# One sequence of 2388 steps for five engines, replaced by another sequence of the same steps

## The chip, the cores and the metric

The kernel runs on one core of a Trainium2 chip. The metric is the device time of one execution in microseconds (us). Five engines of the core are used, each with an instruction queue of its own that is worked off in order: TensorE (PE), VectorE (DVE), ScalarE (ACT), GpSimd (POOL) and SyncE (SP), which only issues transfers. They meet through semaphores alone.

## What is computed

A test-time-training memory layer, followed by a layer norm, a mixture of eight experts (one per token) and a second layer norm, on 16 sequences of 512 tokens with 256 features, all in float32:

```python
k, v, q = (causal_dwconv(hidden @ W.T, cw, cb) for W, cw, cb in ...)   # 64 features each
alpha, eta, theta = gates(hidden)                                      # one number per token
for c0 in range(0, S, 128):                                            # chunks, in order
    g = clipped_grad(W_state, k[:, sl], v[:, sl])                      # two-layer MLP memory
    (S_state, W_state), W_t = scan(step, ...)                          # S = eta S - theta g; W = (1 - alpha) W + S
    outs.append(silu(q_t @ W1_t.T) @ W2_t.T)                           # read with the weights of that token
out = rmsnorm(concat(outs) @ Wo.T) * norm_g * (hidden @ gW.T + gb)
x = layernorm(hidden + out)
e = argmax(x @ gate_w.T)                                               # one of 8 experts
x = layernorm(x + x @ expert_w[e].T)
```

## The kernel before

The attention part is cut into 16 **units**: chunk c of four (128 tokens) and group g of four (four sequences), numbered 0 to f in hexadecimal, n = 4c + g. Each unit passes through five stages, written as Python generators; every `yield` ends a **step**. A step is written here with its stage, unit and number counted from 0: pf.21 is the 22nd step of `project` of unit f.

- `project` (p): the projections, convolutions and gates. Step 20 (ACT) writes the gate, 21 (SP) stores it to DRAM in four small transfers, 22 (SP) reads it back as `decay` (512 KB, spread over partitions) and `coef` (two small transfers), 23 (SP) loads the next hidden tile. Steps 24 to 27 make `gt`. Step 28 (ACT) is the Exp and, for every second unit, the Ln of the softplus; 29 (DVE) adds, 30 (PE) sums, 31 (ACT) copies `theta`.
- `respond` (s): step 2 (SP) four transfers of q, 3 and 4 (DVE) the scans `keep_t` and `carry_t` that need `coef`, 5 (SP) stores `carry_t`, 6 (SP) waits for that store and reads it back as `carry`, 7 and 8 (DVE) the scans of 512 columns, 9 to 15 the products.
- `learn` (l): the gradient. Step 2 (DVE) `h`, 3 (PE) its transpose, 17 (POOL) an inverse square root, 19 (DVE) the weighted gradient.
- `retrieve` (r): the reading of the memory and, but for the last chunk, the state update.
- `epilogue` (e): output projection and norms. Step 9 (POOL) adds the residual with one accumulating transfer into `y`, 10 to 13 (DVE) take its statistics, then ACT writes the rows, PE and DVE pick the expert, and the last four steps (39 to 42 in units c to f, 37 to 40 in the others) are POOL's indirect scatters of 128 rows each into `sorted_rows`. The step before them makes the `index`: on DVE (step 38) in units c to f.

The expert part works on 36 **pairs** of tiles of the sorted rows: x0 `load` (SP, one value load and two transfers per pair), x1 `turn` (PE transposes, ACT copies), x2 `multiply` (PE, then DVE statistics and, last, the token numbers), x3 `scale` (ACT square root, DVE), x4 `send` (ACT writes `os`, then POOL issues two indirect transfers to `out`, one a step). x4.1 is pair 0's first output transfer. Which tile belongs to which expert is only known after the routing, in four **tables** (y0, m0, n0, z0) that wait for 12, 14, 15 and 16 units; a table's pairs wait also for these units' scatters. Pair 0's load waits further for the end of `project` of unit f, `theta` (pf.31) included, as the tiles share SBUF with it. w0 loads the expert weights (w0.0, SP, 1 MB in two transfers) and adds twice the identity (w0.1, w0.2, DVE); g0 prepares the gate weights.

What is issued when, on every engine, is one string, `ORDER`: two characters name a generator, and one step of it is issued. Each engine's queue holds its instructions in that order; so a step whose operand is late holds up everything behind it on the same engine, whichever unit that belongs to.

```python
    for i in range(0, len(ORDER), 2):
        next(steps[ORDER[i:i + 2]])
```

Waits are written with the step: `wait(e, names)` makes engine e wait for named results, and leaves the wait out where an earlier one covers it. PSUM banks are handed out in the order of the string (`Slots`, `LateSlots`).

Of the kernel before, what the change touches and what calls it, by code (L numbers as in the profile page):

```python
# [1417 lines left out]


ORDER = (  # L1420
    "p0p0p0p0g0p1p0p0p0p0p0p0p0p0p0p0p0p1p0p0p0p1p0p0p0p1p0p1p0p0p1p1p1p1s0p1p1p1p1p1p1p1p1p1p1p1p0p1l0p0s0p1p1l0p2p0l0p1p1l0"
# [3 lines left out]
    "l2p3s2r1l2s3l3p3p3s2l3p4p3e0s3s3p4l2s2p4p4p4s2r1s2p5l2e0p4r1l3e0p4p4p4e0e0e0r1p4p4p4p4p4p4p4l3p4p3p4p4r0p4e0r1l3s3e0e0l3"
    "r1e0e0p3p4l2r1p4e0l3l3s4l3l3l2p4s2e0l3e0e0r1s4e0l3l3s3r2e0r2l3r0e0s3l3p4e0r2l3s3e0r1l3r2r0e0l4l4e1s3p4s4s4s3e1s3l3l3s4l3"
    "e1e0r2s3r2e1l4e0p5e1e1p5e1p5l4e1p5p5l4e0p5l4p5l4r2e1e0l4e0s3s4p5p5l4p5p5p5p5p5r1e0p5s3p5p5e0s4p5e0e1p5p4p5r1e1p4e1e1e0e1"
    "r2l4p5l4r2l4r3e2p5p4e1s4l4s5l4e2s5p5r2e2r3l4r3e0s4s4r2e1p5s4e1e2l5e1l4r3s5p5p5s4e1s5p6e1e2r2p5p5l4p6s5p6e2e2s4e2p5l5p6r3"
    "p6l4l5s5e2p6s5r3l5p6s4p6p5p6l5p5s4l4l5r3l5p6p6e1p6p6p6p6l4p6p6p6p6p6e1l5e0e1r3e1l5e2r3p6e1e0e1r4e1r2l5e1e1e2r2e2p6p6e2l5"
    "r4l5l5e2r4e3l5s5e3p6e1e2s4e3e2e2r3e2l6e2e3e2s6r4r3s5p6e3l5s5p7e3e3s6s6e3l5s5s5e3r4r4e2e2l6l5e2s5e2r3p7l5p7l5p7l6s5e2s6l6"  # L1430
    "p7e2p7l5l6r4e1p7l6s6e1l6p7p7l6p7e3e1e2e2e1p7e1e2r4e2l6p7s6p9e1p7e1p7e3p7p7p7p7e2p7p7p6p7p6l6s5e3r4l6e3s5l6p7p7r3e1p7l6s6"
    "e3e1p7p7p8p6e1r5e4s6p7e1r3p7e2p7e3r5e4e4s7s7l6r4p7s6e3s7l7l6e3e3e3r5r5e4s7s6s6e3r4l6p8s6e4e4e4e4p8l7e4l6p8p8p8s7e2l6l7r5"
    "p8e2p8e2l7p8p8r5s6e2r5p8s7r4p8e3p8p8p8p8p8p8p8p8p8p7p7l7p8r5l6l7r5e3e3s7l6l7r5s7e3r5e3e2l7e3e2r6l7p8l7e2r4p8s6s6e3r6e4r6"
    "e3s6e3e4s8l7e4l7e3l7l7e4s8e2r4e4p8s7l7s8p8e5r6e2l8e5s7s8s7s7l8e5e4s8l7e3e4e4e4r6e4e4e5e5l7r6r6e3p9e5e5e5p9p9p9l7l7p9e5e3"
    "e4r6p9e3p9s7e3r5p9p9l8p9l7p9p9p9p9e3p9s7e3p9e3p9p9p9p9e4e4r5r6s8p8p9e4l8s7s7l8e4e4r7r5e4e5r7s8e3pal8r7e5p9p8e5p9e3l8e3p8"
    "e5e5p9s9l8r6l8s9p9e5s8e4p9l8l8r7e4p9p9l8e6r6p9s9e5l8s8e5l8s9e6e6s8l8e4e5r7s9s8e6s8r7l8e5l9papbe5l8l8e6e6s8l9pae6pae6papa"
    "papae4s8s9r7e6e5p9e4pas8pal9e4papapapapapapae4e4pae4r6papapae5par7pdl9l9s8l9e5p9e4s9l8pae4e5l8l9l9e4sal9l9e6e5s9r7r7e5e6"
    "r7r6l9r8e5r8e6sapapce5e6e6l9e4pal9e4e5r7r6l9l9e7r8s9par8sas9e6e7e7lae7e6s9s9l9l9s9e6lae6l9e5e6lal9e5r8r8sae6e7e7pbs9pbpb"
    "sapbpbe5pbe7pbe7pbr8l9s9e7e5e5e5lapbsapbpbs9lapbpapbpbe5e5pbpbe5lapbe5pbpblapbpfe6lalae7e6e6e7r8r9pbe6papbpae6pbe7r8lae6"
    "e7pbe6e6pbr9e6e5pbsbsae5r9pbpblae7lar7lar9lae7sasbsbe6r7e8e8sae6lae8e7pbe7e7e7r8salasalbe8sapce7sblbe6e8pcpclae8sar8r9la"  # L1440
    "e8e8sae8pcsasblbpce6pcpcr9r9pbe6pcpce6pce6pcpcpce6r8pcpcpcpcpcpcsbpce7pce7pblblbe7sbpcr9e6e6r9lbe7r9sae7lblbr9lasclae7e7"
    "sblbrae7r8e8rasclblblbe7lbrae9e6e8e8r8lbe8pcrae8sbe6lbsbe9e7r9e9sbpcsblbe8e8e8e7e7rae8e8sce9e8pclce9lbe9ralce9pdpde9pdpd"
    "e7pde9e7pdscpdpdlbralce8lbpdrasbe7e8lbrae7pdscpdpdpdr9e7e7pdpde7sbpdpdpde8pdpdsce8r9lcpce8rblce8e8sbe8pclcpdrae8e9e7rbea"
    "e9e9e9e9pcsblclce8rblcscsce7e9pdpdpdlcraeasde8eapdsce9e9rbe9e9ealce9lceaeasdeaeaeapdsdlcpee8rascscpde9pdrbrbsde9e9pelcrb"
# [12 lines left out]
    "x1x2x2efx2x4x2efefefz0z0x2x1x1x2z0x4x3x0x3x3x2x4z0x2efx1z0x4x2x2z0x1x3x1x2x2x2efefefx2x1x1x3x1x3x4x2z0x2x4x3x4z0x4x4x1x0"
    "z0x4x4x2x3x2x3x0x2x2x2x4x2x4x0x2x1x2x4x1x3x1x4x2x4x1x4x3x2x2x4x2x1x3x4x2x3x4x4x2x3x0x4x2x0x3x2x1x3x2x3x4x0x1x4x2x4x4x1x3"
    "x2x1x2x4x3x4x2x2x0x4x2x2x1x3x4x3x2x4x1x2x2x4x1x1x2x4x3x2x4x0x0x4x2x4x1x3x2x2x1x4x3x4x3x2x1x2x4x2x2x4x0x4x1x2x3x4x3x2x4x2"
    "x2x3x3x1x2x4x0x2x1x4x2x4x2x3x4x3x4x1x2x1x2x4x3x2x4x3x2x1x4x4x2x2x3x3x2x2x4x4x4x2x2x2x3x3x4x4x4x4"  # L1460
)


# [45 lines left out]
```

How the kernel before makes its waits and increments, by code:

```python
    def wait(self, e, *names):  # L85
        need = {}
        for name in names:
            if int(name.rsplit(".", 1)[1]) >= 0:
                who, n = self.at[name]
                need[who] = max(need.get(who, n), n)
        for who, n in need.items():
            if self.reached[e, who] < n:
                self.engines[e].wait_ge(self.sem[who], n)
                self.reached[e, who] = n
# [54 lines left out]
def build(nc, dram):  # L150
# [122 lines left out]
        fills += [(leap[:, 1:, NE - 1:NE], float(REGION // P))]  # L273
        fills += [(digit_value[:, j:j + 1], float(NE ** j)) for j in range(DIGITS)]
        fills += [(region_part[0:D, e:e + 1], 64.0 * e) for e in range(NE)] + [(region_part[D:P, e:e + 1], 66.0 * e) for e in range(NE)]
        coef = [sb(f"coef{i}", [2 * NB, 2, P]) for i in range(2)]
        fills += [(c[:, :, :], 0.0) for c in coef]
        fills += [(state[g][D:P, :, :, :], 0.0) for g in range(G)]
        for dst, value in fills:
            nc.vector.memset(dst, value).then_inc(s_fill, 1)
        n_const = 0
        n_fill = len(fills)
        pool.wait_ge(s_fill, n_pool_fill)
        def pool_const(instruction):
            nonlocal n_const
# [11 lines left out]
        pool_const(diagonal(ident_g[:, 0, :], 0, [[-1, D]]))
        pool.wait_ge(s_const, n_const)
        pool_const(diagonal(ident_g[:, :, :], -D, [[0, 2], [-1, D]]))
# [7 lines left out]
        s_prep = sem("s_prep")
        nc.vector.wait_ge(s_proj, 16 * n_proj)
        nc.vector.tensor_scalar(bias_ae[:, :], bias_ae[:, :], 0.5, None, ALU.mult).then_inc(s_prep, 1)
```

## Time and profile before

| | |
|---|---|
| time, median of 3 runs | 504.05 us (502.85 to 504.98) |
| span of the profiled execution, first to last instruction | 498.6 us |
| the median less that span | 5.4 us |
| PE, DVE, ACT, POOL busy | 435.3, 392.7, 313.3, 274.6 us |
| mean granted TensorE clock | 0.961 |

The profiled execution is listed by its span alone; no time of its own beside the span is shown. So a sum made on the trace is made against 498.6 us, and is compared with the runs by adding the 5.4 us that lie around the span in the median run. Busy time counts an instruction's whole record; for PE the end of a record is modelled.

### The profile page before, as it was taken

To read this page: it belongs to the slowest core of one execution; us is meant where nothing else is said; L and a number is where in the kernel's file an instruction comes from. 1 tells how busy PE (TensorE), PEld (TensorE's weight loads), DVE (VectorE), ACT (ScalarE), POOL (GpSimd) and SP (SyncE) were. 2 spreads that over 40 slices of the span, in tenths; PEclk is the share of its full clock that TensorE was granted. 3 is DMA by queue.
4 is the path that set the end of the run, shared out by engine and by line. 5 is a ranking of instruction groups with operands and counts; after the bars stand their busy time and mean duration, and the time that the engine had idled before them with its cause. 6 is when DMAs were issued, how large, how long until landed. Compare 5 with 4: busy or idle time off the path is not lost.

```text
span 498.6 us, 11093 instructions
## 1 busy us (share of the span) xinstructions
PE 435.3 (87%) x3506; PEld 332.3 (67%) x3506; DVE 392.7 (79%) x1233; ACT 313.3 (63%) x791; POOL 274.6 (55%) x353
## 2 busy tenths in 40 slices
...
DMA packets 61353, 73.20 MB, mean 147 GB/s; under 512 B 17293, under 2 KB 48206, under 8 KB 61296
## 3 DMA queue, kind: packets, MB, share of 16 engines
...
q8 instruction: 29, 0.48, 0.4%
...
## 4 chain that ended last, share of the span: by engine, by line
PE 35%; DMA 19%; DVE 16%; issue 10%; POOL 9%; ACT 9%; SPq 2%; POOLq 0%; DVEq 0%; ACTq 0%
DMA sorted_rows<-rows,index 7%; PE bank L523 6%; PE bank L624 5%; PE bank L1352 4%; DMA out<-os,xs_token 4%; POOL sorted_rows L1127 4%; ACT rows L1049 4%; DVE y L1007 3%; PE bank L544 3%; POOL index L1123 2%; DMA front<-sorted_rows 2%; DMA y<-in_hidden 2%; DVE kq_in L573 2%; ACT junk L990 2%; PE bank L1057 1%
## 5 line engine op out<-in xcount | busy, mean ns | idle before, releaser
L1127 POOL DMA_INDIRECT sorted_rows<-rows,index x64 | 77.0, 1203 | 27.0 <-issue 12.2
L1397 POOL DMA_INDIRECT out<-os,xs_token x71 | 70.1, 987 | 36.6 <-DVE mv L1026 14.1
L573 DVE SCALAR_TENSOR_TENSOR kq_in<-shared,conv_w,kq_in 128x256 f32<-128x256 f32 x144 | 60.7, 474 | 8.9 <-ACT kq_in L564 8.8
L523 PE MATMUL bank<-front 128*64 128x256 f32 x512 | 61.6, 394 | 6.8 <-DMA front<-in_w_kv 4.7
L624 PE MATMUL bank<-front 128*128 128x256 f32 x256 | 62.5, 388 | 0.7 <-DVE gt L629 0.7
L1352 PE MATMUL bank<-shared,front 128*128 x212 | 53.0, 394 | 5.3 <-ACT front L1331 1.8
L523 PEld LDWEIGHTS bank<-front 128*64 128x64 f32 x512 | 37.0, 141 | 26.5 <-DMA front<-in_hidden_t 5.7
L624 PEld LDWEIGHTS bank<-front 128*128 128x128 f32 x256 | 46.8, 193 | 8.8 <-issue 1.6
L1352 PEld LDWEIGHTS bank<-shared,front 128*128 128x128 f32 x212 | 39.4, 195 | 13.2 <-issue 8.5
L1049 ACT ACTIVATE rows<-y,rstd 128x256 f32<-128x256 f32 x64 | 34.0, 590 | 18.5 <-DMA sorted_rows<-rows,index 14.4
L1015 POOL DMA_DIRECT2D y<-in_hidden x16 | 16.1, 1007 | 35.7 <-DVE y L1007 27.8
L1007 DVE SCALAR_TENSOR_TENSOR y<-bank,rms,gt 128x256 f32<-128x256 f32 x64 | 26.9, 473 | 9.3 <-ACT rows L1051 8.0
L1392 ACT ACTIVATE os<-bank,rs 128x256 f32<-128x256 f32 x53 | 27.1, 562 | 11.0 <-DMA out<-os,xs_token 7.9
L544 PE MATMUL bank<-front 128*128 128x512 f32 x64 | 31.5, 615 | 0.0
L990 ACT ACTIVATE junk<-bank 128x256 f32<-128x256 f32 x64 | 24.5, 383 | 10.1 <-PE bank L980 8.5
L1357 DVE BATCH_NORM_STATS2 st<-bank 128x6 f32<-128x256 f32 x53 | 20.1, 420 | 11.4 <-PE bank L1352 11.2
L1020 DVE BATCH_NORM_STATS2 stats<-y 128x6 f32<-128x256 f32 x64 | 23.9, 411 | 4.0 <-DMA y<-in_hidden 4.0
L1331 ACT ACTIVATE front<-bank 128x512 f32<-128x512 f32 (+1 forms) x30 | 17.6, 586 | 14.1 <-PE bank L1327 14.1
L564 ACT ACTIVATE kq_in<-shared,conv_b,conv_w 128x256 f32<-128x256 f32 x48 | 25.4, 596 | 0.0
L1327 PE MATMUL bank<-ident,front 128*128 128x128 f32 x118 | 18.5, 283 | 7.6 <-DMA front<-sorted_rows 7.6
L629 DVE TENSOR_TENSOR gt<-bank,bias_g 128x512 f32<-128x512 f32 x32 | 21.6, 678 | 3.1 <-PE bank L624 3.0
L841 POOL TENSOR_TENSOR small<-norms 128x8 f32<-128x8 f32 x12 | 4.2, 353 | 35.7 <-DVE norms L836 35.7
...
## 6 DMA issues: line engine op xcount, KB each, us to landing
...
front<-in_hidden_t SPq DMA_DIRECT2D x16, 512.0 KB, 6.1
decay<-gate_clear SPq DMA_DIRECT2D x16, 512.0 KB, 4.8
y<-in_hidden POOLq DMA_DIRECT2D x16, 512.0 KB, 5.6
q<-kq_in SPq DMA_DIRECT2D x64, 64.0 KB, 2.9
...
hq<-hq SPq DMA_DIRECT2D x64, 64.0 KB, 2.6
shared<-in_w_expert SPq DMA_DIRECT2D x2, 1024.0 KB, 11.9
```

The source lines that it names most:

```text
L523: ins = pe.matmul(halves[half(side), kind, :, :], w[:, k, kind * D:(kind + 1) * D], pairs[:, k, side, :, :], start=k == 0, stop=k == KH - 1)
L544: ins = pe.matmul(bank[:, :], w_ae[:, k, :], xt[:, k, :], start=k == 0, stop=k == KH - 1)
L564: act.activation(kq_in[i2][:, kind, :, :], raw[g][:, kind, :, 0:P], ACT.Identity, bias=conv_b[:, kind:kind + 1], scale=conv_w[:, kind, 0:1]))
L573: dve.scalar_tensor_tensor(dst, raw[g][:, kind, :, tap:tap + P], conv_w[:, kind, tap:tap + 1], dst, ALU.mult, ALU.add))
L624: ins = pe.matmul(bank[:, (b % 2) * H:(b % 2 + 1) * H], xt[:, k, b * P:(b + 1) * P], w_g[:, k, :], start=k == 0, stop=k == KH - 1)
L990: mark("act", n(f"ssq{b}"), act.activation(junk[:, :], wo[b], ACT.Square, scale=H ** -0.5, accum_out=ssq[:, b:b + 1]))
L1007: mark("dve", n(f"gated{b}"), dve.scalar_tensor_tensor(Y[:, b, :], wo[b], rms[:, 1, b:b + 1], gt[g][:, b, 0:H], ALU.mult, ALU.mult))
L1049: act.activation(R[:, b, 0:H], Y[:, b, :], ACT.Identity, bias=rstd[:, 2, b:b + 1], scale=rstd[:, 1, b:b + 1])
L1127: pool.indirect_dma_start(sorted_rows[:, :], bass.IndirectOffsetOnAxis(index[i2][:, b:b + 1], 0), R[:, b, :], None, bounds_check=NE * REGI ...
L1352: ins = pe.matmul(both[:, i, :], xs_t[t % TURNED][:, i, k, :], w_expert[:, k, bass.ds(expert, 1), :], start=k == 0, stop=k == KH - 1)
L1392: act.activation(os_[o][:, i, :], both[:, i, :], ACT.Identity, bias=rs[o][:, 2, i:i + 1], scale=rs[o][:, 1, i:i + 1]))
L1397: pool.indirect_dma_start(out[:, :], bass.IndirectOffsetOnAxis(xs_token[t % LOADS][:, i:i + 1], 0), os_[o][:, i, :], None, bounds_check=TO ...
```

## The change

`ORDER` is replaced as a whole. Each generator is stepped as often as before, 2388 steps in all, and the steps of one generator keep their order; what changes is how generators are interleaved. The lines hold 60 steps each. The first, the 28th to 30th (the end of the attention part) and the 33rd and 34th (the outputs under way) of both:

```diff
-    "p0p0p0p0g0p1p0p0p0p0p0p0p0p0p0p0p0p1p0p0p0p1p0p0p0p1p0p1p0p0p1p1p1p1s0p1p1p1p1p1p1p1p1p1p1p1p0p1l0p0s0p1p1l0p2p0l0p1p1l0"
...
-    "pfpfebpfecpeecrdseleebecpfrdpelepfpfealepfseealfebecebecececleecselfeasfebebserdebpfeblfserdleseebleebpfeblerdealepeleec"
-    "lfpfsfeapflfw0ebebealfebeblfebsfleebebebebpfrdebeblesfecpfy0y0sfy0pfeceby0rdecpfedecedecpfecpfley0ecebedy0edpfsfececlfec"
-    "ecy0leedlelfecsfeblflfededrerex0edlfeclfecedx0x0ecw0lfx1w0ecsfsfrex0sfecx1x1eclfx2sflfx2x1x2x2x0x3x1x1x2sfx3ededededx1ec"
...
-    "x4edx2x1rfx2x3x1x3x2rfedrfm0x1edx2x2edx4m0x3x0rfx3m0x3m0eex4x4eeeeeeedeex4x1efx4x1x2x1efefeex4eex2x1x1x2efx2eex3edefx2x0"
-    "x2x2eeeex0eeeex0x1edefedx4efefx1edefx4efx2x4x2x3x2x3x2m0m0x1x1x4x3eeeex2x0x2x4m0eex3x3x1x2x4x2x2x4x3x2x4x3eex2m0x4x3x0x1"
...
+    "p0p0p0p0p0p0p0p0p0p0p0p1p1p1p0p0p0p0p1p0p0p1p0p0p0g0p0s0p1p1p1p1s0p0p1p1p1p0p1p0p1p1p1p1p1p0p1p1p1p1l0p0l0p0l0l0s1l0s1p0"
...
+    "eblepfleecpfpfpfecpfsfebrbpfpfebeardlepelelerbecpflfecpeecpfleecebealfeclfsfebseebebrdleebrdeaebseleebsfebebleleealfrdlf"
+    "leeblfseebeblerdeclfpfebebebebw0y0sepfecy0ebeblesfeclfecpfpfecseecpfecrdecebpflfpfselfecebeceby0y0edsfpfw0edleecedpfy0ec"
+    "lfecpflflededy0ededy0sfededpfeclesfx0ecleececrelfsfececresflfedx0sfx1ecx1w0x2x0sfx1sfx0edreecedx1edecrex2x2x2ecx0x3edx3x1"
...
```

Read by engine, the places that the prediction speaks of are these. **SP**, end of the attention part: before `pf.21 pf.22 w0.0 sf.2 sf.5 sf.6 x0.0`, after `sf.2 pf.21 w0.0 pf.22 sf.5 sf.6 x0.0`. **DVE** there: before w0.1 stands behind y0.6 and ed.8, after it stands between sf.4 and pf.29; between sf.3 and pf.29 six steps are new there (se.11, pf.25, ec.16, lf.8, se.12, w0.1) and two are gone (ec.10, y0.1). **ACT** there: before `rd.8 pf.28 ed.1 ec.15 ed.2 ed.3 pf.31 ec.17 ... ec.21`, after `ec.15 rd.8 lf.9 ec.17 ec.18 pf.28 ed.1 ec.19 ed.2 ec.20 ec.21 ed.3 pf.31`. **PE**: before `x1.0 sf.9 ec.26 x1.2 x2.0`, after `x1.0 ec.28 x2.0 x1.2`. **DVE** at the outputs: before `ed.37 ... ee.10 ee.11 ee.12 ee.13 ed.38`, after `ed.37 m0.1 x2.29 ed.38 ... ee.10`. **POOL** at the outputs: before `x4.20 ed.39 ed.40 ed.41 ed.42 x4.22 ef.9`, after `x4.20 ed.39 x4.22 ed.40 x4.23 ed.41 x4.25 ef.9 x4.26 x4.28 ed.42`; before `x4.38 ee.39`, after `x4.41 ee.39`; before `x4.50 ef.39 to ef.42 x4.52`, after `x4.50 ef.39 x4.52 x4.53 ef.40 x4.55 ef.41 ef.42 x4.56`. **DVE** at the start: before `l0.17 s0.12 s0.14 s1.4 p2.10 to p2.18 l1.2 s0.15 l0.19`, after `s1.4 s0.11 p1.29 s1.7 s0.12 l0.17 l1.2 p2.10 to p2.18 s1.8 l1.5 l1.6 l0.19`.

## Rows read from the trace of the kernel before

**Rows 1.** The page: busy us, share of the span and instructions of each engine.
```profile
PE 435.3 (87%) x3506; PEld 332.3 (67%) x3506; DVE 392.7 (79%) x1233; ACT 313.3 (63%) x791; POOL 274.6 (55%) x353
```

**Rows 2.** Windows: busy us (instructions) of PE, PEld, DVE, ACT, POOL; clock, DMA share, GB/s.
```profile
50.00:350.00 300.00, 285.84 (x2556) 216.27 (x2558) 263.74 (x654) 197.15 (x516) 171.68 (x231) 0.99 0.51 128
...
378.40:498.60 120.20, 92.57 (x593) 75.09 (x593) 73.30 (x396) 75.88 (x187) 88.71 (x90) 0.93 0.59 174
```

**Rows 3.** POOL in order of time: start, us, instruction, idle before and its releaser.
```profile
378.46 1.03 POOL L1397 DMA_INDIRECT out<-os,xs_token  x1 [13.77 <-DVE mv L1026]
...
380.88 1.08 POOL L849 TENSOR_TENSOR small<-small,minus_half 128x4 f32<-128x4 f32 x1
383.56 1.03 POOL L1397 DMA_INDIRECT out<-os,xs_token  x1 [1.60 <-ACT os L1392]
...
407.84 0.97 POOL L1127 DMA_INDIRECT sorted_rows<-rows,index  x1 [2.12 <-DVE xs_token L1368]
...
430.09 0.98 POOL L1127 DMA_INDIRECT sorted_rows<-rows,index  x1 [1.03 <-ACT rs L1375]
...
449.28 0.98 POOL L1127 DMA_INDIRECT sorted_rows<-rows,index  x1 [0.30 <-DVE row_of L1224]
...
496.55 0.97 POOL L1397 DMA_INDIRECT out<-os,xs_token  x1 [0.30 <-issue]
```

**Rows 4.** DVE in order of time, 405 to 408 us.
```profile
405.56 1.41 DVE L1020 BATCH_NORM_STATS2 stats<-y 128x6 f32<-128x256 f32 x4 [2.22 <-DMA y<-in_hidden]
406.88 0.15 DVE L1123 CAST index<-where_f 128x4 int32<-128x4 f32 x1
```

**Rows 5.** SP's queue in order of time, 341 to 372 us: start and issue time.
```profile
343.42 0.48 SPq L605 DMA_DIRECT2D gate_clear<-gate  x1
...
346.25 0.57 SPq L611 DMA_DIRECT2D coef<-gate_rows  x1
346.92 1.42 SPq L1259 DMA_DIRECT2D shared<-in_w_expert  x2
348.38 7.47 SPq L676 DMA_DIRECT2D q<-kq_in  x4
...
360.57 1.13 SPq L698 DMA_DIRECT2D carry<-carry_rows  x2
363.46 8.60 SPq L1317 DMA_DIRECT2D front<-sorted_rows  x9
```

**Rows 6.** DMA issues: count, KB together, median us from issue to landing.
```profile
decay<-gate_clear SPq DMA_DIRECT2D x16, 512.0 KB, 4.8
...
shared<-in_w_expert SPq DMA_DIRECT2D x2, 1024.0 KB, 11.9
```

**Rows 7.** DVE in order of time, 350 to 358 us.
```profile
352.42 0.41 DVE L681 TENSOR_TENSOR_SCAN keep_t<-coef,zeros 8x128 f32<-8x128 f32 x1 [1.09 <-DMA coef<-gate_rows]
...
356.94 0.66 DVE L643 TENSOR_TENSOR front<-front 128x512 f32<-128x512 f32 x1
```

**Rows 8.** ACT in order of time, 350 to 363 us.
```profile
351.32 1.28 ACT L640 ACT_TABLE_LOAD   x1
352.61 0.63 ACT L640 ACTIVATE front<-front 128x512 f32<-128x512 f32 x1
...
359.41 0.18 ACT L653 ACTIVATE theta<-bank 128x8 f32<-128x8 f32 x1 [0.87 <-PE bank L649]
```

**Rows 9.** PE in order of time, 352 to 384 us.
```profile
366.43 0.63 PE L1327 MATMUL bank<-ident,front 128*128 128x128 f32 x4 [0.70 <-DMA front<-sorted_rows]
...
370.35 0.63 PE L1327 MATMUL bank<-ident,front 128*128 128x128 f32 x4 [2.08 <-DMA front<-sorted_rows]
371.61 3.60 PE L1352 MATMUL bank<-shared,front 128*128 x8 [0.63 <-issue]
```

**Rows 10.** PE in order of time, 36 to 54 us.
```profile
44.89 0.66 PE L782 MATMUL bank<-ident,h 128*128 128x128 f32 x2 [4.27 <-DVE h L775]
```

**Rows 11.** DVE in order of time, 31 to 48 us.
```profile
38.95 0.72 DVE L729 TENSOR_TENSOR ab_q<-q,carry 128x512 f32<-128x512 f32 x1 [2.87 <-DMA ends<-keep_rows]
```

More of the change, by code:

```diff
@@ L1425 @@
[L1425 to L1444, printed above, removed]
@@ L1457 @@
[L1457 to L1460, printed above, removed]
+    "p0p0p0p0p0p0p0p0p0p0p0p1p1p1p0p0p0p0p1p0p0p1p0p0p0g0p0s0p1p1p1p1s0p0p1p1p1p0p1p0p1p1p1p1p1p0p1p1p1p1l0p0l0p0l0l0s1l0s1p0"
@@ new lines @@
+    "l0p1l0p1s0s0l0l0l0s0s0s1s0s1l0p0p1s0l0p1s0p1l0s0l0l1p2p1p2l0l0s0s1s1p1s0l0p1s1p2p2p2l1s1p2p2p2p2s0p2l0l1p2p2p2p1p2p2p2p2"
+    "p2p2s1p3p2l1p2l1l1s0p2p2p1l1l0l1p4l0s1s1l1r0r0l1p2s1l1l1s1s0r0s0p2l1p2l1l1r0l2l1s2r0r0p3s2p3s2l1s1s2p3s2s2r0l2p3p3l1s1p3"
+    "p3p3p3r0l2p3p3p3p3s2p3p3p3p3l1p3p3l2p2p3p3l2p2p6l1p3l2r0e0p3l2e0e0l2l2p5p3s2r1r1s3e0r1l2l2l2p3r1l2p2r0l2e0s1e0s3s3s2l2l3"
+    "e0s2r0s2s2l3e0e0l2s2p3s3p3l2r1l2p4p4p4s3p3p3p4p4s2l3p4s2e0l3e0e0r1s3l3p3p4p4e0e0p4p3r1r0p4p4s3p4p4l3p4p4l3l3p4p4p4p4l3e0"
```

43 lines of the change are left out of this document (33 added, 10 removed).

## Prediction

> **What bounds the kernel now.** I read the page's busy times first, then the windows, then the queues of POOL, SP, DVE and PE in order of time. No engine is full over the whole span: PE has 87%, DVE 79% [rows 1]. The reader should see two stages with different limits in the windows [rows 2]. From 50 to 350 us PE is busy for 285.84 of 300 us: the attention part runs at PE's pace, and another order can win there no more than PE's 14.2 us of idle time. From 378.4 us to the end PE is busy for 92.57 of 120.2 us, and POOL, with 90 instructions, for 88.71 us of its own records.
>
> POOL's queue shows why that share understates it [rows 3]. Its indirect transfers follow each other at a fixed distance: from the start at 449.28 to the one at 496.55 us there are 37 steps of 1.277 us, without one longer gap. (47.27 / 37 = 1.278; a record of 0.97 us and 0.30 us in which it waits for nothing.) From x4.1 at 378.46 us to the end of the last record at 497.52 us lie 119.06 us. In them POOL has 71 output transfers, 16 scatters and 2 transfers of the residual, 89 x 1.277 = 113.7 us, and one inverse square root of 1.08 us. That leaves 4.3 us of waits, of which three make 3.85: 1.60 - 0.30 = 1.30 before 383.56 (pair 1's `os`), 2.12 - 0.30 = 1.82 before 407.84 (ed.39), 1.03 - 0.30 = 0.73 before 430.09 (ee.39). So the end is the start of x4.1, plus 114.8 us that no order of these steps can shorten, plus POOL's waits. The chain of waits hides this, as it jumps from POOL's issue gaps to whatever ended near them.
>
> **The change, part by part.** Four things can move the end: how the work starts, PE's pace in the middle, the moment at which x4.1 is ready, and POOL's waits behind it. The same work is on each engine in both, but for one item below.
>
> *The start.* PE stands idle for 4.27 us before l1.3, which waits for l1.2 on DVE [rows 10]; l1.2 stood behind p2's nine convolution steps, and these behind s0.12, which waited 2.87 us for a transfer [rows 11]. The new order puts l1.2 ahead of the convolutions, but l0.19 falls behind s1.8, l1.5 and l1.6, three steps that I estimate at 2 us together, near three times the 0.72 us of a product over 512 columns [rows 11], and r0.0 on PE waits for l0.19. Until p3.1 PE has the same set of steps in both. I take 0.5 us won; bounds: 4.3 us won (the gap goes whole), 2 us lost (l0.19's delay whole).
>
> *The middle.* Counted by what precedes it on PE, each unit's last `project`, `learn` and `epilogue` step stands within 19 us of its old place, with both signs, and at x2.0 the sum is back at -0.8 us. I counted for each kind of wait (transfer of the residual, scatter, gates, carry, gradient) how much PE work stands between the step that starts it and the step that needs it; means and minima are alike in both orders. I take 0 with 4 us to either side; the bound for a gain is the 14.2 us of idle PE [rows 2], for a loss nothing but the likeness of the orders.
>
> *The table loads.* ACT's functions come in sets, and a load stands where the set changes in ACT's order, so their number depends on the order. By the string, Exp of unit e now follows a square root (ec.3), and Exp of unit f another (ec.15): two loads more. One takes 1.28 us, and the Ln behind it starts at 352.61, 0.01 us after the load's end [rows 8]: 2.6 us more on ACT, which has 103 us of idle time between 50 and 350 us [rows 2]. The first is hidden there, the second stands before pf.28 and is counted next. The Trainium skill (ScalarE: Activation LUTs, What ACT_TABLE_LOAD costs) puts a switch at 2.66 us, since it adds a drain of 1.38 us to the load's 1.283 us, and it advises against just such an interleaving; the row agrees on the load and shows no drain. By the Trainium skill the two would cost ACT 5.3 us.
>
> *The readiness of x4.1.* Before, the chain is: `coef` lands, `keep_t` at 352.42, the softplus sum pf.29 at 356.94 [rows 7], `theta` at 359.41 [rows 8]; SP was behind that anyway, since sf.6 went out at 360.57 and pair 0's first transfer at 363.46 [rows 5]. Then x1.0 at 366.43, and x2.0 only at 371.61, as PE's queue held x1.2 ahead of it, which waited for pair 1's load until 370.35 [rows 9].
> Won: x2.0 now stands ahead of x1.2. x1.0 takes 0.63 us, ACT's copy some 0.6, so x2.0 could start at 367.8 instead of 371.61: 3.8 us.
> Lost: the 1 MB of expert weights is now issued before pf.22, so `coef` goes out after it on the same queue. Before, `coef` was out at 346.82, 0.1 us ahead of the weights; the four transfers behind the weights took 7.47 us to issue, the two of sf.6 after them 1.13 [rows 5]. The weights' median is 11.9 us to landing, that of the 512 KB of `decay` 4.8 [rows 6]. I take `coef` as landing 1.6 us later, `keep_t` at 354.0 (bounds: nothing, if the transfers share the engines freely; 5 to 7.5 us, if it lands with the weights, 11.9 to 14.4 us after 345.4). Behind it on DVE stand six steps more ahead of pf.29; estimated from the 0.66 us of a sum over 512 columns [rows 7], two such, two of half the width, w0.1 of twice the width and ec.16 make 3.4 us. On ACT, pf.28 now has the second table load (1.28) and four steps of unit c and f ahead. That puts pf.29 at about 362 instead of 356.94. And pf.31 stands behind three more row steps of ec and ed.3's table load (0.6 us each, as the Ln, and 1.28 [rows 8]): `theta` at about 367 instead of 359.41. Pair 0's load then starts there, 4.4 us later than before, where SP came to it between 361.70, the end of sf.6, and 363.46 [rows 5]; I take 362.6. Sum: 4.4 - 3.8 = 0.6 us lost. Bounds: 3.8 won (`theta` isn't late enough to hold SP), 9 lost (`coef` lands with the weights, and x2.0 waits then for other things).
>
> *POOL's waits.* ed.39's 1.82 us: the index ed.38 ran on DVE at 406.88, behind unit e's statistics, which waited 2.22 us for the residual's transfer [rows 4]. In the new queue ed.38 stands ahead of those statistics, while POOL comes to ed.39 after the same x4.20: gone, 1.8 us. ee.39 comes two output transfers later, 2.55 us, more than its 0.73 us: gone. Pair 1's 1.30 us stays, as ACT has the same row steps of ed ahead of x4.3. New waits: unit f's last scatter comes three transfers later against pair 26, whose load needs it. In the old queue 18 transfers stand between them, 23 us, now 15, 19.2 us; and the new ACT order has x4.66 ahead of the copy that waits for that load. I see no new wait there; if one arises, it is bounded by the 3.8 us of the three transfers. Sum: 2.5 us won; bounds 3.9 won, 1.3 lost.
>
> Altogether -0.5 + 0 + 0.6 - 2.5 = -2.4 us on the 498.6 us of the span. With the 5.45 us by which the median run exceeds the span, 504.05 - 2.4 = **501.6 us**.
>
> **The rivals.**
> *A: as summed*, 501.6 us, from 499 to 504 by the middle's uncertainty.
> *B: `theta` doesn't hold the load.* Then the 3.8 us of x2.0 count in full: 501.6 - 4.4 = 497.2 us. For it: SP, not `theta`, was late before, by 3 us. Against: the added steps on DVE and ACT.
> *C: slower, as `coef` is held up by the expert weights.* One queue, and the weights ahead. It costs DVE the wait at sf.3, and everything up to x0.0 is behind that: `keep_t` at 357.3 to 359.8 instead of 354.0, 3.3 to 5.8 us more, in the middle 4.6: 506.2 us. It decides as soon as `keep_t` is later than 354.0 + 2.4 = 356.4. For it: the 7.47 us of issue behind the weights. Against: before, the 512 KB of `decay` lay ahead of `coef`, and `keep_t` still ran 5.6 us after `coef` was out. [...]
> *D: no change.* The waits taken from POOL return at other places, since ACT's `os` is only a few microseconds ahead of it: 504 us.
>
> **How the numbers follow.** About 0.5%, 2.5 us, is what a measurement of this kernel can tell from no change, so 501.5 is the border to faster. Chances: A 0.38, half of it on the faster side; B 0.20; C 0.24; D 0.18. Faster: 0.19 + 0.20 + 0.02 of D = 0.41. Same: 0.19 + 0.14 = 0.33. Slower: 0.24 + 0.02 = 0.26. The range reaches from B less the uncertainty of the start to C plus that of the middle: 494.5 to 509.5; A's own is 499 to 504.
>
> **What would show it.** In the new profile ed.39 and ee.39 should start 1.28 us after their forerunners; x2.0 should follow x1.0 by about 1.5 us instead of 5.2; `keep_t` of unit f should come at 354 (A, B) or past 356.4 (C); POOL's 1.277 us steps should run from x4.1 to the end. The prediction is wrong if x4.1 moves by more than 4 us from 378.5, if PE's idle time between 50 and 350 us changes by more than 4 us, or if POOL gathers new waits behind x4.1.

## The result: 1.2% slower, and the profile after

| | before | after |
|---|---|---|
| time, median of 4 runs each | 503.45 us (501.10 to 504.98) | 509.26 us (506.98 to 511.41) |
| span of the profiled execution | 498.6 us | 507.1 us |
| x4.1, pair 0's first output transfer | 378.46 us | 385.39 us |
| from x4.1 to the end of POOL's last record | 119.06 us | 120.65 us |

The ratio is 1.012, with a 95% interval of 1.0061 to 1.0178. The forecast was 501.6 us; the range of 494.5 to 509.5 us holds the time, at its upper end, but the likeliest side was wrong. The spans differ by 8.5 us: x4.1 is 6.9 us later, and 1.6 us are added behind it. Ratios and intervals here use the runs in the chip's faster state alone; the profiled executions of h1, c1 and c3 below count as slower ones, so that their distances weigh less.

The windows of the new profile (columns as in [rows 2]) show where not to look. From 50 to 350 us PE is as busy as before, and behind x4.1 POOL has 88.85 us of records, where it had 88.71. The stretch between is the odd one: it is 7 us longer, and PE is 62% busy in it at a mean granted clock of 0.76. The last line is the same stretch in the kernel before: 71% and 0.82.

```profile
50.00:350.00 300.00, 285.46 (x2564) 218.79 (x2564) 266.99 (x657) 199.08 (x521) 163.21 (x231) 0.98 0.55 135
...
350.00:385.39 35.39, 22.12 (x132) 17.64 (x133) 23.53 (x82) 18.57 (x41) 6.48 (x8) 0.76 0.49 135
...
385.39:507.10 121.71, 92.47 (x593) 75.33 (x592) 72.19 (x385) 75.74 (x186) 88.85 (x90) 0.94 0.58 172
...
350.00:378.40 28.40, 20.28 (x135) 16.33 (x129) 21.11 (x68) 17.51 (x39) 6.23 (x7) 0.82 0.75 214
```

SP's queue after, in order of time (start, issue time). The expert weights go out ahead of `coef`, as the diff says, and pair 0's transfers start at 370.43 instead of 363.46 [rows 5]:

```profile
344.87 1.45 SPq L1259 DMA_DIRECT2D shared<-in_w_expert  x2
348.03 0.88 SPq L609 DMA_DIRECT2D decay<-gate_clear  x1
...
349.32 0.30 SPq L611 DMA_DIRECT2D coef<-gate_rows  x1
...
362.64 1.15 SPq L698 DMA_DIRECT2D carry<-carry_rows  x2
370.43 7.53 SPq L1317 DMA_DIRECT2D front<-sorted_rows  x8
```

ACT after, in order of time. This is the heart of the loss. The softplus (L635, L640) stands behind ec.15 (L1030), which waits 7.37 us; three loads of function tables follow, and `theta` (L653) ends the chain at 367.32 instead of 359.41 [rows 8]. The last two lines come in again below: the table of pair 0's square root and pair 0's `os`:

```profile
357.18 0.30 ACT L1030 ACTIVATE rstd<-mv,eps_ln 128x4 f32<-128x4 f32 x1 [7.37 <-DVE mv L1026]
...
359.34 1.28 ACT L635 ACT_TABLE_LOAD   x1
360.63 0.42 ACT L635 ACTIVATE front<-front 128x256 f32<-128x256 f32 x1
361.07 1.28 ACT L640 ACT_TABLE_LOAD   x1
362.36 0.63 ACT L640 ACTIVATE front<-front 128x512 f32<-128x512 f32 x1
...
365.82 1.28 ACT L994 ACT_TABLE_LOAD   x1
367.11 0.30 ACT L994 ACTIVATE rms<-ssq,eps_rms 128x4 f32<-128x4 f32 x1
367.32 0.16 ACT L653 ACTIVATE theta<-bank 128x8 f32<-128x8 f32 x1
...
381.27 1.28 ACT L1375 ACT_TABLE_LOAD   x1
...
384.02 1.00 ACT L1392 ACTIVATE os<-bank,rs 128x256 f32<-128x256 f32 x2
```

DVE after, in order of time. ec.15's wait is DVE's: `keep_t` waits for `coef` until 355.15, and unit c's statistics stand behind it. Later ed.4 (L997) waits 3.01 us for ed.3's square root on ACT (the trace names the neighbour, `theta`), and pair 0's table, y0.6 (L1233), is behind ed.4:

```profile
355.15 0.41 DVE L681 TENSOR_TENSOR_SCAN keep_t<-coef,zeros 8x128 f32<-8x128 f32 x1 [3.46 <-DMA coef<-gate_rows]
...
363.02 0.69 DVE L643 TENSOR_TENSOR front<-front 128x512 f32<-128x512 f32 x1 [0.56 <-ACT front L640]
...
367.52 0.18 DVE L997 RECIPROCAL rms<-rms 128x4 f32<-128x4 f32 x1 [3.01 <-ACT theta L653]
...
369.35 0.17 DVE L1233 CAST rows_of_table<-row_of 128x40 int32<-128x40 f32 x1
```

PE after, in order of time. The same late square root holds ec.22 (L1057), whose bank ed.5 to ed.8 free; x1.0 stands behind it, and x2.0 comes 3.1 us after x1.0, where it was 5.2 [rows 9]:

```profile
370.05 1.97 PE L1057 MATMUL bank<-ident,rows 128*128 128x128 f32 x8 [3.88 <-DVE y L1007]
...
375.07 0.66 PE L1327 MATMUL bank<-ident,front 128*128 128x128 f32 x4
...
378.19 1.99 PE L1352 MATMUL bank<-shared,front 128*128 x8 [2.35 <-DVE stats L1020]
```

POOL after, in order of time. The 1.60 us at x4.4 [rows 3] are 0.48, and ed.39 (412.33) and ee.39 follow at 0.30, so the three waits that I named are gone or nearly so, x4.4's too, which I had let stay. But there are new ones: 1.40 at x4.10, 1.23 at x4.31, 1.34 at ef.39, and smaller ones of up to 0.85. All waits beyond 0.30 us add up to 5.3 us, against 4.1 before. The steady pace has changed as well: from 478.08 to 505.06 us there are 21 steps of 1.285 us, where the kernel before had 1.277 [rows 3]. Over 89 transfers that is 0.7 of the 1.6 us:

```profile
385.39 1.06 POOL L1397 DMA_INDIRECT out<-os,xs_token  x1 [13.72 <-ACT sq L833]
...
389.31 1.22 POOL L1397 DMA_INDIRECT out<-os,xs_token  x1 [0.48 <-ACT rs L1375]
...
400.96 0.98 POOL L1397 DMA_INDIRECT out<-os,xs_token  x1 [1.40 <-ACT rs L1375]
...
412.33 0.98 POOL L1127 DMA_INDIRECT sorted_rows<-rows,index  x1 [0.30 <-DVE rs L1378]
...
428.43 0.98 POOL L1397 DMA_INDIRECT out<-os,xs_token  x1 [1.23 <-ACT score_t L1074]
...
453.13 0.98 POOL L1127 DMA_INDIRECT sorted_rows<-rows,index  x1 [1.34 <-DVE mvs L1363]
...
478.08 0.98 POOL L1397 DMA_INDIRECT out<-os,xs_token  x1 [0.30 <-DVE rs L1378]
...
505.06 0.98 POOL L1397 DMA_INDIRECT out<-os,xs_token  x1 [0.30 <-issue]
```

The start was no gain: l0.19 came at 50.8 us instead of 45.3, and at 118 us e2.4 was 9.3 us late. But ec.0 started at 334.10 against 335.59, so this was made up before 335 us.

### The profile page after: what moved, and what is told of

Read it like the earlier page. It is cut to its first block, busy times and chain, and to the rows that moved or that the text cites. A ratio compares the mean times of both kernels' runs of the same rounds, so it can differ in the third digit from the quotient of the medians.

```text
span 507.1 us, 11067 instructions
## 1 busy us (share of the span) xinstructions
PE 436.4 (86%) x3506; PEld 336.0 (66%) x3506; DVE 394.4 (78%) x1233; ACT 314.5 (62%) x793; POOL 265.6 (52%) x353
## 4 chain that ended last, share of the span: by engine, by line
PE 36%; DVE 18%; ACT 16%; DMA 13%; issue 7%; SPq 5%; POOL 4%; DVEq 0%; POOLq 0%; ACTq 0%
PE bank L1352 6%; DMA y<-in_hidden 5%; PE bank L523 5%; PE bank L624 4%; ACT rows L1049 4%; DVE kq_in L573 4%; PE bank L544 2%; DVE y L1007 2%; DMA sorted_rows<-rows,index 2%; ACT junk L990 2%; DMA coef<-gate_rows 2%; PE both L1352 2%; SPq L257 2%; DVE st L1357 1%; DMA gate_clear<-gate 1%
## 5 line engine op out<-in xcount | busy, mean ns | idle before, releaser
L1127 POOL DMA_INDIRECT sorted_rows<-rows,index x64 | 73.4, 1147 | 24.3 <-issue 12.1
L1352 PE MATMUL bank<-shared,front 128*128 x236 | 59.6, 400 | 14.9 <-ACT rs L1375 6.3
L1352 PEld LDWEIGHTS bank<-shared,front 128*128 128x128 f32 x236 | 44.5, 197 | 24.1 <-issue 18.5
L624 PEld LDWEIGHTS bank<-front 128*128 128x128 f32 x256 | 48.1, 197 | 7.7 <-issue 1.7
L1015 POOL DMA_DIRECT2D y<-in_hidden x16 | 16.0, 997 | 40.7 <-DVE y L1007 26.7
L841 POOL TENSOR_TENSOR small<-norms 128x8 f32<-128x8 f32 x12 | 5.9, 494 | 58.4 <-DVE norms L836 58.4
L1392 ACT ACTIVATE os<-bank,rs 128x256 f32<-128x256 f32 x59 | 29.9, 562 | 9.0 <-DVE rs L1380 6.4
L1357 DVE BATCH_NORM_STATS2 st<-bank 128x6 f32<-128x256 f32 x59 | 22.4, 421 | 14.8 <-PE bank L1352 14.6
L1061 ACT ACTIVATE rows_t<-bank 128x512 f32<-128x512 f32 x32 | 18.5, 594 | 11.7 <-PE bank L1057 11.5
L1057 PE MATMUL bank<-ident,rows 128*128 128x128 f32 x128 | 20.2, 293 | 4.2 <-DVE y L1007 4.2
```

Source lines behind the costliest of these rows:

```text
L624: ins = pe.matmul(bank[:, (b % 2) * H:(b % 2 + 1) * H], xt[:, k, b * P:(b + 1) * P], w_g[:, k, :], start=k == 0, stop=k == KH - 1)
L1127: pool.indirect_dma_start(sorted_rows[:, :], bass.IndirectOffsetOnAxis(index[i2][:, b:b + 1], 0), R[:, b, :], None, bounds_check=NE * REGI ...
L1352: ins = pe.matmul(both[:, i, :], xs_t[t % TURNED][:, i, k, :], w_expert[:, k, bass.ds(expert, 1), :], start=k == 0, stop=k == KH - 1)
L1357: mark("dve", f"x_st{i}.{t}", dve.bn_stats(st[o][:, i, :], both[:, i, :]))
L1392: act.activation(os_[o][:, i, :], both[:, i, :], ACT.Identity, bias=rs[o][:, 2, i:i + 1], scale=rs[o][:, 1, i:i + 1]))
```

## Experiments

**How they are read.** Profiled executions differ by several us before the stretch in question (ec.0 lies between 330.3 and 342.4 us), so I use two distances within one execution: from ec.0 to x4.1 (42.9 before, 51.3 after), and from x4.1 to POOL's last record (119.1 and 120.7). Each profile is of one execution, so these distances have a spread of their own. Six kernels have one and the same order up to x4.1 (before, h3, c2, o1, o2, o3), and their first distance lies between 42.3 and 46.4 us. Behind step 1810, four have exactly the old order (before, h1, h2, c1: 117.7 to 120.3 us) and five exactly the new one (the changed kernel, w1, w2, w3, w123: 117.9 to 120.6 us). So a difference of 3 or 4 us between two profiles shows nothing by its size alone; which wait came or went tells more. Ratios are to the kernel before on the same chip, with 95% intervals; where none is given, none could be had.

### Which part of the string loses

The string is cut at two places of the old order, behind step 1590 (about 335 us) and step 1810 (x4.1). Each part is either old or in the order that its steps have among themselves in the new string.

```diff
            steps 1-1590   1591-1810   1811-2388
 before     old            old         old
+h1         new            old         old
+h2         old            new         old
+h3         old            old         new
+h13        new            old         new
```

h1, new first part: 

> The first 1590 steps of the old string stand in the new order among themselves; everything behind them is in the old order. Theory 1 (the loss is made where the attention part ends, between w0.0 and x4.1): at 335 us the new order was not behind in its trace (ec.0 1.5 us ahead), so 502 to 504 us, x4.1 within 1.5 us of 378.5. Theory 2 (the start's delay, up to 9 us at 118 us, or the middle leaves engines behind that are late at the end of the attention part): 507 to 510 us, x4.1 at 383 or later.

h2, new middle part, from here on the window: 

> Steps 1591 to 1810 of the old string (pf.21, w0.0, y0, x0.0 and x4.1 lie in them) stand in the new order among themselves; before and behind them the old order. Theory 1: x4.1 comes 6 to 8 us later than 378.5 and the time is 508 to 511 us, all of the loss. Theory 2: within 1.5 us of 503.5.

h3, new outputs: 

> Old order up to step 1810 (x4.1), then the remaining 578 steps in the new order. Theory 1: x4.1 at 378.5; POOL's waits behind it are 1.6 us more than before, as in the changed kernel, so 504 to 506 us. Theory 3 (the outputs' order is the loss): 508 us or more. My prediction's own term would be 2.5 us won: 501 us.

h13, new but for the window: 

> The changed order with steps 1591 to 1810 put back into the old order. Theory 1: x4.1 back at 377 to 379.5, POOL's waits 1.6 us more than before: 502.5 to 505.5 us. Theory 2: 507 us or more.

| | median, us | ratio | ec.0 to x4.1 | x4.1 to last record |
|---|---|---|---|---|
| h1 | 501.7 (before 502.0) | | 44.2 | 118.0 |
| h2 | 510.6 | 1.0138 (1.0029 to 1.0248) | 51.2 | 117.7 |
| h3 | 505.6 | 1.0067 (1.0026 to 1.0109) | 46.4 | 121.2 |
| h13 | 503.4 | 1.0068 (1.0016 to 1.0120) | 42.6 | 121.5 |

Theory 1 holds: the window alone gives the whole 51 us, and without it they are gone, in the distance and in the time. The first part costs nothing that these runs show. The new outputs cost 0.67% or 3.4 us of time in h3 and h13, whose second distance is the longest of all these kernels but one (o4). For the changed kernel itself a loss by the outputs is not shown: with exactly its outputs the distance is 117.9 to 120.6 us, no more than with the old ones, and h2, with the old outputs, loses as much time as the changed kernel.

The pace of the steady transfers goes with the window too. It is 1.285 or 1.286 us in all eight kernels that have the new window (the changed kernel, h2, w1, w2, w3, w123, c4, o4), and 1.277 or 1.278 us in all twelve with the old one. What in the window sets it was not tried; none of w1 to w3 brings it back.

In h1 and h3 x4.1 stood later than expected (382.9 and 382.1 us), h1's since ec.0 itself was at 338.7.

### What in the window

Three repairs of the changed kernel, one for each suspect, and all together. w1, on ACT (and ec.16 on DVE):

```diff
-ec.15 rd.8 lf.9 ec.17 ec.18 pf.28 ed.1
+pf.28 ec.15 rd.8 lf.9 ec.17 ec.18 ed.1
```

> The changed kernel with pf.28 put back ahead of ec.15 (with rd.8 and ec.16 behind it); pf.28 then needs nothing of unit c, and the two added table loads are gone. Theory 1a (the softplus was late because it stood behind ec.15, which waits by ec.14 and keep_t for coef): theta at about 364 instead of 367.3, pair 0's first transfer 4 us earlier than 370.4, x4.1 about 47 us after ec.0 starts instead of 51.3 (43 to 46 in the old window), time 505 us. Theory 1b (coef behind the expert weights is the loss): less than 1.5 us won, 508 us. Theory 1c (y0.5 and y0.6 behind ed.4): 507 us, as ed.4 comes earlier with ed.3.

w2, on SP:

```diff
-pf.21 w0.0 pf.22
+pf.21 pf.22 w0.0
```

> The changed kernel with w0.0 moved behind pf.22, so that coef is issued ahead of the expert weights, as before. Theory 1a: keep_t about 2.5 us earlier than 355.15, and with it ec.15, pf.28 and theta: x4.1 about 49 us after ec.0, time 507 us. Theory 1b: all of the loss is gone, x4.1 at 43 to 46 us after ec.0, 503 us.

w3, on DVE:

```diff
-ed.4 y0.5 ed.5 ed.6 y0.6
+y0.5 y0.6 ed.4 ed.5 ed.6
```

> The changed kernel with y0.5 and y0.6 moved ahead of ed.4 on DVE. Theory 1a: the table is there at 365 instead of 369.4 and pair 0's first transfer goes out 1.2 to 2 us earlier, behind theta; but x1.0 stands on PE behind ec.22, which waits until 370.0 for ed.7 and so for the same square root, and behind re.0: x1.0 gains 0.6 us at most, time 508.5 us. Theory 1c: 3 us won, 506 us.

w123: 

> The three edits together on the changed kernel. Theory 1a: keep_t, softplus, theta and the table as early as before or earlier, x4.1 43 to 45 us after ec.0, time 502 to 503.5 us (POOL's waits behind it stay, 1.6 to 3 us more than before). Theory 2a (the window's loss is spread over more steps than these three moves): 505 us or more.

Distances from the start of ec.0, and how long x2.0 took on PE (us):

| | keep_t | theta | pair 0's transfer | x1.0 | x2.0 | x4.1 | x2.0 takes | median |
|---|---|---|---|---|---|---|---|---|
| before | 16.8 | 23.8 | 27.9 | 30.8 | 36.0 | 42.9 | 3.60 | |
| after | 21.1 | 33.2 | 36.3 | 41.0 | 44.1 | 51.3 | 1.99 | |
| w1 | 21.2 | 31.1 | 32.8 | 37.6 | 40.8 | 50.2 | 3.77 | 505.1 |
| w2 | 17.5 | 29.7 | 32.8 | 37.8 | 41.0 | 49.6 | 3.44 | 505.5 |
| w3 | 21.3 | 33.5 | 34.7 | 40.7 | 43.8 | 52.6 | 3.60 | 509.3 |
| w123 | 17.5 | 28.5 | 29.6 | 34.8 | 37.9 | 45.1 | 1.99 | 502.8 |

Up to x2.0 each run did about what theory 1a said: w1 and w2 brought pair 0's transfer 3.5 us forward each, w3 1.7 us, of which x1.0 kept 0.2, as it stands behind ec.22 and re.0. x4.1 fell short in w1 to w3, since x2.0 took 3.4 to 3.8 us there and 1.99 in the changed kernel: a clock that fell, told below. If that excess counts one for one, which is an assumption, the distances are 48.4, 48.2 and 51.0 us; the gains of 2.9, 3.1 and 0.3 add to 6.3, and w123 gained 6.2 of the 8.4 us. So two causes carry most of the window's loss, the softplus behind ec.15 and `coef` behind the weights, and neither alone is the loss (1b and 1c fall). Their sizes are rough, as each is the difference of two profiles; that both count is better seen in the steps on the way, where w2 alone has `keep_t` back at 17.5 us, and w1 has `theta` earlier with `keep_t` unmoved. In time the single repairs aren't told apart: ratios 1.0088 (1.0046 to 1.0131), 1.0109 (1.0067 to 1.0151) and 1.0125 (1.0039 to 1.0212); the medians, on one chip, go the way of the distances, w1 and w2 about 4 us below w3.

w2's SP queue, and the next fence its DVE, show the price of the order on the queue: `coef` is out at 344.94, `keep_t` runs 2.9 us later without a wait; in the changed kernel these are 5.8 us.

```profile
344.94 0.29 SPq L611 DMA_DIRECT2D coef<-gate_rows  x1
345.27 1.56 SPq L1259 DMA_DIRECT2D shared<-in_w_expert  x2
```

```profile
347.83 0.41 DVE L681 TENSOR_TENSOR_SCAN keep_t<-coef,zeros 8x128 f32<-8x128 f32 x1
```

### My two credited gains, alone on the old order

c1 is x2.0 ahead of x1.2 on PE, c2 is ed.38 right behind ed.37 on DVE:

```diff
-x1.0 sf.9 ec.26 x1.2 x2.0
+x1.0 sf.9 ec.26 x2.0 x1.2
```

> The kernel before with one move on PE: x2.0 ahead of x1.2. My prediction's term (3.8 us won): x2.0 about 2 us after x1.0 instead of 5.2, x4.1 3 us nearer to x1.0 (9 us instead of 12.1), POOL's waits behind it as before, 3 us won of the time. Theory D1 (the outputs behind x4.1 have no slack on ACT and DVE, so a gain ahead of them returns as a wait of POOL): x4.1 2 to 3 us nearer to x1.0, but the wait at x4.4, 1.6 us before, grows by about as much; time within 1 us of the kernel before.

```diff
-ed.37 m0.1 x3.13 m0.2 m0.3 ee.10 ee.11 ee.12 ee.13 ed.38
+ed.37 ed.38 m0.1 x3.13 m0.2 m0.3 ee.10 ee.11 ee.12 ee.13
```

> The kernel before with one move on DVE: ed.38 right behind ed.37, ahead of unit e's statistics. My prediction's term: ed.39's wait of 1.82 us is gone, and the distance from x4.1 to POOL's last record (119.1 us, 117.7 to 118.0 in the other kernels with the old outputs) shrinks by 1.8 us; time 1.8 us less. Theory D1: the wait is gone at ed.39 and comes back within the next ten of POOL's transfers, behind an os of ACT or a transfer of the residual; the distance shrinks by less than 0.7 us.

c3 adds to both x2.5 and x2.6 ahead of ed.10, x3.3 and x4.3 behind x3.2, x4.9 ahead of ee.2: 

> Both moves on the kernel before, and what feeds POOL next moved with them: x2.5 and x2.6 ahead of ed.10 on DVE, x3.3 and x4.3 right behind x3.2 (ahead of ed.17 to ed.21 on ACT), x4.9 ahead of ee.2 and ee.3. Under D1 a gain needs the operands behind it moved too: x4.1 9 to 10 us after x1.0, no wait over 0.5 us at x4.4, x4.10 and ed.39, 2 to 4 us less than before. If ACT or DVE has no time left at all, the waits return further on: within 1 us of before.

c4 is the changed order up to x4.1 with w1, w2 and w3, then the old outputs with c2's move: 

> The changed order up to x4.1 with the three repairs of its window, then the old outputs with ed.38 behind ed.37. The window's loss and the outputs' loss (1.6 to 3 us) are both taken out, so by theories 1 and 1a nothing of the loss is left: within 1.5 us of the kernel before, or up to 2 us below it.

c1: ratio 0.9971 (0.9916 to 1.0026); x1.0 to x2.0 3.4 us instead of 5.2, and x1.0 to x4.1 11.2 instead of 12.1: of the 3.8 us, 0.9 reached x4.1. x4.4's wait stayed at 1.60, where D1 looked for it, but those at ed.39 and ee.39 grew to 2.68 and 1.72, and the distance behind x4.1 is 120.3 us, 1.3 more than before: in this profile the gain did come back as waits, at other places. c2: 0.9976 (0.9938 to 1.0015); the distance behind x4.1 is 116.8 us, 2.3 less than before and 0.9 to 1.2 less than in h2 and h1, and ed.39 follows at once: nearer to the term than to D1, though within the spread. Neither time is told from no change. c3: 1.0017 (0.9969 to 1.0065); x4.1 came 9.2 us after x1.0, but waits of 1.96, 1.90 and 1.01 us stood in POOL's queue soon after, and the distance was 119.4: pulling more forward displaced other work, as D1 has it. c4: 0.9995 (0.9955 to 1.0036), so the loss is out of the time. Its profile still has x4.1 49.3 us after ec.0, where w123, nearly the same up to there, has 45.1: w0.1, which the new order has ahead of pf.29 on DVE, waited 2.73 us for the weights, now issued last, and x2.0 took 3.4 us. The repair of the window is not a full one.

### Why POOL waits more behind x4.1

o1, on c2, on POOL:

```diff
-ed.39 ed.40 ed.41 ed.42 x4.22
+ed.39 x4.22 ed.40
...
-x4.50 ef.39 ef.40 ef.41 ef.42 x4.52
+x4.50 ef.39 x4.52 x4.53 ef.40 x4.55 ef.41 ef.42
```

> The kernel before with ed.38 behind ed.37 (as in the run with that move alone), and on POOL the scatters of units d, e and f later among the outputs, nearly as in the new order (ed.40 behind x4.22, ed.41 behind x4.25, ed.42 behind x4.28, ee.39 behind x4.41, ee.40 behind x4.44, ee.41 and ee.42 behind x4.46, ef.39 behind x4.50, ef.40 behind x4.53, ef.41 and ef.42 behind x4.55). Theory S (POOL's order of scatters costs the waits): x4.1 to POOL's last record grows from 116.8 to 118 us or more, with waits at x4.22 to x4.31 and at ef.39. Theory F (what feeds the outputs on ACT, PE and DVE costs them): 116.5 to 117.3 us, 499 to 501 us.

o2, on the kernel h3 (old to x4.1, new behind it), on PE and ACT:

```diff
-ef.0 x2.32 x1.20
+x1.20 ef.0 x2.32
-ef.1 x4.21 ee.15 ef.2 ee.17 ef.3 ee.18 x1.21
+x1.21 ef.1 x4.21 ee.15 ef.2 ee.17 ef.3 ee.18
```

> The kernel with the old order up to x4.1 and the new one behind it (121.2 us from x4.1 to POOL's last record), with x1.20 and x1.21 put ahead of ef.0. Theory F: x2.40 starts 30.5 to 31.5 us after x4.1 instead of 33.0, os of x4.30 39 to 40.5 us instead of 42.5, the wait at x4.31 (1.52) is gone, and the distance falls to 119.5 to 120.3 us. Theory S: it stays at 121.

o3, o2 with, on ACT:

```diff
-ee.1 ee.2 ee.3 x4.9
+ee.1 x4.9 ee.2 ee.3
```

> The run before with ee.2 and ee.3 moved behind x4.9 on ACT. Theory F: the wait at x4.10 (1.46) goes too, distance 118.3 to 119.3 us, time 502 to 504 us. If POOL's waits only move on (D1), the distance stays where x1.21 alone brings it.

o4: 

> The changed order throughout, with the three repairs of the window and the two of the outputs. If these five are the whole loss: x4.1 43 to 45 us after ec.0, POOL 118 to 119.3 us from x4.1 to its last record, time 499.5 to 502 us, not told apart from the kernel before.

o1: 503.5 us, ratio 1.009 (1.0038 to 1.0141), against 0.9976 for the kernel without this move: the scatters' places alone cost about 1.1%. The distance is 120.5 instead of 116.8 us, and one wait makes 3.1 of these 3.8 us. POOL in that run: with ed.39 issued, x4.22 is next, and its `os` isn't ready.

```profile
406.66 0.97 POOL L1127 DMA_INDIRECT sorted_rows<-rows,index  x1 [0.31 <-issue]
411.07 0.97 POOL L1397 DMA_INDIRECT out<-os,xs_token  x1 [3.44 <-DVE y L1007]
```

ACT in the same run: x4.21 writes that `os` only now, behind the norms of units e and f. In the old queue the three scatters filled this time.

```profile
409.73 1.00 ACT L1392 ACTIVATE os<-bank,rs 128x256 f32<-128x256 f32 x2
```

The new order avoids this wait by having x4.21 earlier on ACT, ahead of ef.2, and so x1.21 came behind the norms: in h3 it ran 31.5 us after x4.1, in h1 25.1, and x2.40 on PE at 33.0 instead of 30.4. o2 tested that: x2.40 at 30.7, x4.30 at 40.7 instead of 42.5, the wait at x4.31 gone, one of 1.18 at x4.34 in its place; the distance fell from 121.2 to 119.6 us, and with o3 to 118.1. POOL in h3, and in the next fence in o2:

```profile
425.94 0.97 POOL L1397 DMA_INDIRECT out<-os,xs_token  x1 [1.52 <-ACT score_t L1074]
```

```profile
425.92 0.97 POOL L1397 DMA_INDIRECT out<-os,xs_token  x1 [1.18 <-ACT os L1392]
```

So I read both theories as one chain: scatters later, the output copy earlier, an input copy later. The first link is shown by o1, in the wait and in the time. The rest is argued: the waits named went or moved as expected, but the distances of o2 and o3 lie within the spread of the new outputs as they are, and in time o2 (1.0125, 1.0034 to 1.0217) and o3 (1.012, 1.0005 to 1.0236) show no gain over h3. o4 missed: 502.5 us, 1.003 (0.9976 to 1.0083), with x4.1 at 45.2 us as expected, but the distance at 122.2 us. There x3.49 stood on DVE behind x2.105, pair 26's statistics, which wait for the last table's load; x4.73 waited 2.40 us for it. The same place cost 0.85 us in the changed kernel.

### A version faster than both

d1 is c1 and c2 together: 

> The kernel before with x2.0 ahead of x1.2 and ed.38 right behind ed.37, nothing else. If both gains stand and add: ratio 0.994 to 0.996, 498.5 us. Under D1 (no slack behind x4.1) the first is lost again: 0.997 to 0.999.

d2 has the new order of the first 1590 steps besides: 

> The same two moves, and the first 1590 steps in the new order. If the new first part is worth its 1.5 us: ratio 0.991 to 0.994. If it is worth nothing (the run with it alone was 0.3 us from the kernel before): as the run beside it, within 0.2%.

d1: 499.9 us, ratio 0.9936 (0.9897 to 0.9976). d2: 495.6 us against 500.9, ratio 0.9872 (0.9819 to 0.9925), more than expected. Both are clear of no change. In d1 x4.1 comes 41.5 us after ec.0 and 10.2 after x1.0, but the distance behind it is 118.9 us, with waits of 0.81 at x4.22 and 1.92 at ee.39. POOL of d2, first and last output: 116.45 us from the one start to the last record's end, x4.1 41.1 us after ec.0.

```profile
377.54 1.03 POOL L1397 DMA_INDIRECT out<-os,xs_token  x1 [10.75 <-DVE mv L1026]
...
493.02 0.97 POOL L1397 DMA_INDIRECT out<-os,xs_token  x1 [0.30 <-issue]
```

Whether the new first part is worth its share is not shown: the two intervals overlap, no run had d2's first part alone with an interval, and ec.0, at 336.5 us in d2, is no earlier than with the old first part and the same window (335.6 to 337.8 us, c1 and c3 left out). In the profiles of d1 and d2 x2.0 took 1.99 us, at the faster clock level, against 3.60 in the kernel before; how much of the gain is that, no run tells apart.

## Why the prediction was wrong

- **The bound was right in kind.** The end is x4.1, a row of transfers at a steady pace, and POOL's waits: 6.9 us of later x4.1 and 1.6 us behind it make the 8.5 us of the span. But I had the pace as a constant, 1.277 us, and it was 1.285: 0.7 of the 1.6 us are pace, of which the sum had nothing.
- **The start (0.5 us won)** was wrong on the way and near right at its end: l0.19 came 5.5 us later, where my bound was 2, and that ec.0 was 1.5 us ahead all the same is luck. **The middle (0)** was right, 285.46 us of PE against 285.84.
- **The table loads** were counted right: ACT has 793 instructions instead of 791, each load 1.28 us, and the Ln starts 0.01 us after its load. The Trainium skill (ScalarE: Activation LUTs, What ACT_TABLE_LOAD costs) adds a drain to each; the trace again shows none. What seems to have counted was their place, three of them between ec.15 and `theta`; no run has number and place apart.
- **The step that failed is the readiness of x4.1**, 0.6 us lost, measured 6.9. Its parts: `theta` at 367 was right (367.32), though pf.29 waited in the end 0.56 us for the softplus on ACT, a path that I had named but not added up. But I let pair 0's load start with `theta`; it started at 370.43, since the table y0.6 stands behind ed.4, and ed.4 behind ed.3's square root. I had not asked what DVE does between y0.4 and y0.6. x1.0 then lost 1.7 us more, as ec.22 waits on PE for ed.5 to ed.8. And x2.0's 3.8 us were 2.1: x1.1 stands on ACT behind re.1 and its table load and began 0.7 us late, and from the end of x1.1 to x2.0 lie 1.17 us, where I had put 0.1. The same 1.2 us stand there in h2, w1 to w3, w123, c4, o4, d1 and d2; PE reads pair 0's expert number there, but what fills them was not tried. Last, x4.1 came 7.2 us after x2.0 instead of 6.9, though x2.0 was 1.6 us shorter: from its end to `os` went 3.8 us instead of 1.9, as the table of pair 0's square root is loaded on ACT only behind x1.3 (381.27; before at 371.63, while x2.0 ran), and ed.15's wait stands ahead of `os` too. The sum had no such term. Together 7.0 + 1.7 - 2.1 + 0.3 = 6.9 us.

```profile
371.63 1.28 ACT L1375 ACT_TABLE_LOAD   x1
...
377.10 1.02 ACT L1392 ACTIVATE os<-bank,rs 128x256 f32<-128x256 f32 x2
```

- **`coef`**: I took 1.6 us for standing behind the weights; from ec.0 `keep_t` came 4.3 us later (16.8 to 21.1), and the repair won 3.6 of them (17.5). That 354.0 is only 1.2 us off 355.15 is luck, as ec.0 was early. The weights' two transfers were issued at 344.9 and 345.4 us; the second took 9.8 us to land, so it landed at 355.15, and there `keep_t` ran. In h2, w1 and w3, which issue `coef` behind the weights too, `keep_t` ran within 0.3 us of that landing. The Trainium skill (DMA: Bandwidth & Descriptors, Queues, rings and completion order) states that each DMA engine takes its descriptors in ring order and that a completion count lands only after all earlier writes of that engine. It also states that completion over a queue is not first in, first out. The trace agrees with both: `decay`, issued ahead of `coef` as well, landed 8.4 us after 348.03, that is 1.3 us after `keep_t` ran. What misled me was the weights' landing of 11.9 us [rows 6], which was 8.6 here.
- **POOL's waits (2.5 won)** came out 1.6 lost, 0.9 of it without the pace. ed.39 and ee.39 did stop waiting, as said. With ed.38 moved, ed.39's wait is gone in all six runs that have the move on the old order or its outputs (c2, c3, c4, o1, d1, d2); that this is worth 1.8 us is not shown, as the distance is 116.5 to 120.5 us in them (119.1 in the kernel before). ee.39 does not wait in h1 and h2 either, which have the old outputs unchanged, so its 0.73 us was not the order's to lose. I missed what the scatters' later places ask of ACT; I counted only the way to pair 26's load, and there the wait was DVE's.
- **The rivals.** C had the sign and came nearest (506.2), by a mechanism that made about half of what the repairs won back; its threshold of 356.4 was not reached. D's view, that POOL's waits return, fits the outputs, and c1 and d1. B's 3.8 us of x2.0 could not come in full, for the 1.17 us above. The ends of the range do not follow from their own terms (497.2 less 3.8 is 493.4, 506.2 plus 4 is 510.2); the time lies inside either way.
